# Second convolution, second norm and second feed-forward layer run by halves of the batch instead of over the whole batch

## What was changed

The batch is cut into two halves of four (A: batches 0 to 3, B: 4 to 7). A head of the second convolution becomes two half heads of half the columns; ACT copies each out of PSUM into one of 16 buffers (Y1), and DVE multiplies and sums from there. POOL makes eight half products (before: three whole ones) ahead of the gathering of rows, and the rest between and behind the gathers. All 32 half heads are convolved before the expert steps. The way back, norm 3 and the routing are then done for A alone. The experts run as 64 steps g (32 pairs for A, then 32 for B) of one up and one down; each pair's weights are loaded, and split by ACT and POOL, twice. B's multiplications and sums lie in DVE's list between A's steps 2 to 15, B's way back and norm behind steps 16 to 18, B's routing between steps 22 and 30. The shared expert and the loads of the tokens' weights are cut in two as well, and A's result is turned and stored in the middle of B's steps. The core of the diff, added lines only but for the first block:

```diff
...
-EARLY = 3
+HALVES = 2
+ROWS = LT * B // HALVES
+KVS = 8
+CBANK = (2, 3, 4, 5)
...
+        CRTH = CN[:, :, :].rearrange("p b (t c) -> p (b t) c", t=LT)
...
+        KVH = KV[:, :, :].rearrange("p u (s n) -> p (u s) n", s=HALVES)
...
+        Y1 = sb("Y1", [P, H, ROWS * PAIRS])
...
+            def product1(g):
+                n = g // H
+                if g >= KVS:
+                    pool.wait_ge(s_conv[1], g + 1 - KVS)
+                pool.tensor_tensor(pairs(KVH[:, g % KVS, :]), over_j(half_head(CRTH, n, g % H), ROWS),
+                                   over_i(half_head(CRTH, n, g % H), ROWS), ALU.mult).then_inc(s_kv[1], 1)
             pool.wait_ge(s_conv[0], H)
+            pool.wait_ge(s_crth, 1)
+            for g in range(KVS):
+                product1(g)
...
+            for b in range(4):
+                gather(b)
+            for g in range(KVS, KVS + 2):
+                product1(g)
+            rstd_of(2, range(2))
+            for b in range(4, B):
+                gather(b)
+                product1(KVS + b - 2)
+            for g in range(KVS + 6, H):
+                product1(g)
+            rstd_of(2, range(2, 4))
+            for g in range(H, 2 * H):
+                product1(g)
...
+            rstd_of(3, range(2))
+            for q in range(2):
+                low_x(q)
+            for g in range(2):
+                low(0, g + 2, g)
+            with pool.Fori(1, 9) as i:
                 for u in range(2):
+                    lows(2 * i + u, u)
+            lows(18, 0)
+            rstd_of(3, range(2, 4))
+            for g in range(19, 23):
+                lows(g, g % 2)
+            for q in range(2, 4):
+                low_x(q)
+            lows(23, 1)
+            with pool.Fori(12, NP1 - 1) as i:
+                for u in range(2):
+                    lows(2 * i + u, u)
...
+            def conv_out(g):
+                act.wait_ge(s_conv[1], g + 1)
+                if g >= H:
+                    act.wait_ge(s_red[1], g + 1 - H)
+                act.activation(Y1[:, g % H, :], bank(CBANK[g % 4]), ACT.Copy).then_inc(s_y1, 1)
...
+            for g in range(12):
+                conv_out(g)
+            normed_half(2, 0)
+            conv_out(12)
+            turned_half(2, 0, 0)
+            for g in range(13, H):
+                conv_out(g)
+            normed_half(2, 2)
+            turned_half(2, 2, 0)
+            for g in range(H, H + 8):
+                conv_out(g)
+            act.wait_ge(s_in["ws1"], 16)
+            act.activation(WSH[:, :], WS[:, :], ACT.Copy).then_inc(s_wsh, 1)
+            for g in range(H + 8, 2 * H):
+                conv_out(g)
+                if g in (H + 9, H + 11):
+                    u = (g - H - 9) // 2
+                    for part in range(2):
+                        high(part, u, u, 16)
+            normed_half(3, 0)
+            turned_half(3, 0, 6)
+            logits_half(0)
+            exps(0)
+            shared_silu(0)
+            silu(0, 0)
+            high(0, 2, 0, 32)
+            token_weights_out(0)
+            silu(1, 1)
+            high(0, 3, 1, 32)
+            shared_high(0)
+            hidden_high(0, 0)
+            hidden_high(1, 1)
+            with act.Fori(1, 9) as i:
+                for u in range(2):
+                    step(2 * i + u, u, i)
+            steps(18, 20)
+            normed_half(3, 2)
+            steps(20, 21)
+            turned_half(3, 2, 6)
+            steps(21, 22)
+            logits_half(2)
+            steps(22, 25)
+            exps(1)
+            steps(25, 27)
+            shared_silu(1)
+            steps(27, 28)
+            token_weights_out(1)
+            steps(28, 31)
+            shared_high(1)
+            steps(31, 32)
...
+            def times_query1(g):
+                dve.wait_ge(s_y1, g + 1)
+                dve.tensor_tensor(pairs(Y1[:, g % H, :]), pairs(Y1[:, g % H, :]),
+                                  over_j(half_head(VT, g // H, g % H), ROWS), ALU.mult).then_inc(s_z[1], 1)
+            def sums1(g):
+                dve.wait_ge(s_z[1], g + 1)
+                dve.tensor_reduce(half_head(OT, g // H, g % H), pairs(Y1[:, g % H, :]), AX.X, ALU.add
+                                  ).then_inc(s_red[1], 1)
+            dve.wait_ge(s_tv[2], 2)
             dve.wait_ge(s_red[0], H)
+            times_query1(0)
+            for g in range(1, H):
+                times_query1(g)
+                sums1(g - 1)
+            sums1(H - 1)
+            norm_stats(3, lambda q: add_back(1, gt[:, 2:3], q), range(2))
...
+            def step_and_head(g, h):
+                u = g % 2
+                product(g, u)
+                weighted(g, u, g // 2 + 1)
+                times_query1(h)
+                hidden_low(g, u)
+                sums1(h)
...
+            dve.wait_ge(s_tv[2], 4)
+            times_query1(H)
+            times_query1(H + 1)
+            sums1(H)
+            times_query1(H + 2)
+            sums1(H + 1)
+            sums1(H + 2)
+            for q in range(2):
                 high_x(q)
+            times_query1(H + 3)
+            sums1(H + 3)
+            best(0)
+            kept(0)
+            softmax(0)
+            shared_product(0)
+            product(0, 0)
+            product(1, 1)
+            shared_weighted(0)
+            shared_low(0)
+            for g in range(2):
+                weighted(g, g, 1)
+            times_query1(H + 4)
+            sums1(H + 4)
+            for g in range(2):
+                hidden_low(g, g)
+            times_query1(H + 5)
+            sums1(H + 5)
+            h = H + 6
+            for g in range(2, 16):
+                if g % 4 != 1 and h < 2 * H:
+                    step_and_head(g, h)
+                    h += 1
+                else:
+                    step(g, g % 2, g // 2)
+            steps(16, 18)
+            norm_stats(3, lambda q: add_back(1, gt[:, 2:3], q), range(2, 4))
+            steps(18, 22)
+            for q in range(2, 4):
+                high_x(q)
+            steps(22, 23)
+            best(1)
+            steps(23, 24)
+            kept(1)
+            steps(24, 26)
+            softmax(1)
+            steps(26, 28)
+            shared_product(1)
+            steps(28, 30)
+            shared_weighted(1)
+            steps(30, 32)
+            shared_low(1)
+            steps(32, 35)
...
+            def convolve1(g):
+                y = CBANK[g % 4]
+                pe.wait_ge(s_T[1][g % 4], 16 * (g // 4 + 1))
+                pe.wait_ge(s_kv[1], g + 1)
+                if g >= 4:
+                    pe.wait_ge(s_y1, g - 3)
+                near, far = TW[:, g % 4, 0:P], TW[:, g % 4, P:2 * P]
+                early, late = KVH[:, g % KVS, 0:4 * PAIRS], KVH[:, g % KVS, 4 * PAIRS:8 * PAIRS]
+                pe.matmul(PS[:, y, 0:4 * PAIRS], near, early, start=True, stop=True)
+                pe.matmul(PS[:, y, 4 * PAIRS:8 * PAIRS], near, late, start=True, stop=False)
+                pe.matmul(PS[:, y, 4 * PAIRS:8 * PAIRS], far, early, start=False, stop=True).then_inc(s_conv[1], 1)
...
+            def step(g, u, up_half, half, stop=False):
+                up(g + 2, u, up_half)
+                down(g, u, half, stop)
...
+            for g in range(13):
+                convolve1(g)
+            turn_normed_half(2, 0, 0)
+            for g in range(13, H):
+                convolve1(g)
+            pe.wait_ge(s_tv[2], 2)
+            turn_normed_half(2, 2, 0)
+            for g in range(H, 2 * H - 1):
+                convolve1(g)
+            back1(0)
+            convolve1(2 * H - 1)
+            keep_warm(1, WARM_LN)
+            turn_normed_half(3, 0, 6)
+            keep_warm(1, WARM_ROUTE)
+            pe.wait_ge(s_in["rw1"], 16)
+            route_half(0)
+            turn_logits_half(0)
+            pe.wait_ge(s_y1, 2 * H)
+            pe.wait_ge(s_wsl, 1)
+            shared1_up(0)
+            up(0, 0, 0)
+            turn_weights(0)
+            up(1, 1, 0)
+            up(2, 0, 0)
+            shared1_down(0)
+            down(0, 0, 0)
+            step(1, 1, 0, 0)
+            with pe.Fori(1, 8) as i:
                 for u in range(2):
+                    step(2 * i + u, u, 0, 0)
+            back1(1)
+            steps(16, 19)
+            turn_normed_half(3, 2, 6)
+            steps(19, 20)
+            route_half(2)
+            steps(20, 21)
+            turn_logits_half(1)
+            steps(21, 25)
+            shared1_up(1)
+            steps(25, 26)
+            turn_weights(1)
+            steps(26, 30)
+            for g in range(30, 32):
+                step(g, g % 2, 1, 0, g == 31)
+            up(34, 0, 1)
+            shared1_down(1)
+            down(32, 0, 1)
+            for g in range(33, 36):
+                step(g, g % 2, 1, 1)
+            last_turns(0)
+            with pe.Fori(18, NP1 - 1) as i:
+                for u in range(2):
+                    step(2 * i + u, u, 1, 1)
+            for g in range(2 * NP1 - 2, 2 * NP1):
```

(190 more changed lines are left out.)

483 lines of the change are left out of this document (214 added, 269 removed).

## The program it belongs to

```python
x = x + tanh(g_xattn[0]) * L0_xattn(layernorm(x), ...)   # long convolution of products
x = x + tanh(g_ffn[0]) * L0_ffn(layernorm(x), ...)       # 8 experts, best one, and a shared one
x = x + tanh(g_xattn[1]) * L1_xattn(ctx, ctx, layernorm(x), ssm_kernel, D, 8)
x = x + tanh(g_ffn[1]) * L1_ffn(layernorm(x), ...)       # 64 experts, top 8, and a shared one

# L1_xattn: k = v = ctx, q = the normed x; 16 heads of 8 channels
kv = einsum('bhil,bhjl->bijhl', k, v)
y = causal_convolution_over_l(kv, ssm_kernel) + kv * D     # through an FFT in the reference
out = einsum('bijhl,bhil->bjhl', y, q)

# L1_ffn, for each token: W holds the softmax of its 8 best logits, else 0
gate, up = x @ gu_w[e]                                    # for each of 64 experts, 64 wide
out = sum over e of (silu(gate) * up * W[:, e]) @ dp_w[e]
out = out + sigmoid(x @ sh_gate1_w) * ((silu(x @ sh_gate) * (x @ sh_up)) @ sh_down)
```

## The kernel as it stood

| what | us |
|---|---|
| median of 3 runs | 516.53 (516.41 to 517.12) |
| the profiled execution: its own time | 515.15 |
| the profiled execution: its span | 513.4 |
| last block of the first feed-forward layer leaves PSUM (chain) | 158.8 |
| PE starts the fourth head of the second convolution (chain) | 182.3 |
| second convolution ends, PE waits for the way back (chain) | 217.7 |
| first product of the second feed-forward layer (chain) | 236.6 |
| PE waits for the last hidden values (chain) | 501.8 to 505.5 |
| span ends | 513.4 |

### Profiler output for the unedited kernel

How to read it: one execution, slowest core, us unless ns; L and a number is a source line. 1 busy time by engine, 2 the same in 40 slices (tenths; PEclk the granted TensorE clock), 3 DMA queues, 4 the chain that set the end, 5 groups by cost and what they waited for, 6 DMA issues and landing times.

```text
span 513.4 us, 6833 instructions
## 1 busy us (share of the span) xinstructions
PE 481.8 (94%) x1933; PEld 332.5 (65%) x1934; DVE 319.6 (62%) x484; ACT 168.0 (33%) x324; POOL 185.7 (36%) x203
## 2 busy tenths in 40 slices
PE   5949999979998789998999999999999999999995
PEld 2614445445665334456878888888888888888884
DVE  3797995622222579988576565656656665665655
ACT  3500005213331320136434434433443443444341
POOL 4556714371113797643013223132222313222220
PEclk9979999999999989998999999999999999999999
DMA  7377700022231302300544343343434334342412
GB/s 229 114 248 233 255 10 3 31 92 63 84 120 61 93 22 51 112 31 2 124 114 139 81 137 101 113 125 89 136 83 139 102 112 120 94 143 78 137 41 82
DMA packets 29403, 53.19 MB, mean 104 GB/s; under 512 B 4173, under 2 KB 17517, under 8 KB 29390
## 3 DMA queue, kind: packets, MB, share of 16 engines
q1 hardware_dynamic: 19776, 38.94, 26.9%
q10 hardware_dynamic: 8126, 10.03, 6.0%
q0 software_dynamic: 1488, 4.07, 2.3%
HBM read 46.70 MB, written 6.32 MB: 103 GB/s over the span
## 4 chain that ended last, share of the span: by engine, by line
PE 78%; DVE 6%; POOL 4%; issue 2%; DMA 2%; ACT 2%; DVEq 0%; POOLq 0%; ACTq 0%
PE PS L1359 17%; PE PS L1361 17%; PE PS L1360 17%; PE PS L1272 5%; PE PS L1167 5%; PE PS L1168 5%; PE PS L1169 5%; PE PS L1290 2%; PE PS L1096 1%; POOL xsort L468 1%; POOL XS L491 1%; DVE X L801 1%; DVE stt L761 1%; DVE X L844 1%; PE PS L1125 1%
## 5 line engine op out<-in xcount | busy, mean ns | idle before, releaser
L505 POOL TENSOR_TENSOR WL<-WR,WH 128x512 fp32r<-128x512 f32 x64 | 70.4, 1102 | 197.3 <-ACT WH L663 197.3
L1359 PE MATMUL PS<-XH,WH 128*128 128x512 f32 x256 | 99.8, 390 | 0.0
L1360 PE MATMUL PS<-XL,WH 128*128 128x512 f32 x256 | 99.6, 389 | 0.0
L1361 PE MATMUL PS<-XH,WL 128*128 128x512 f32 x256 | 99.6, 389 | 0.0
L698 ACT ACTIVATE HI<-TK 128x512 fp32r<-128x512 f32 x64 | 40.4, 632 | 111.3 <-DVE TK L1032 109.3
L1032 DVE TENSOR_TENSOR TK<-SI,WB 128x512 f32<-128x512 f32 x64 | 71.0, 1110 | 6.4
L1037 DVE TENSOR_TENSOR LO<-TK,HI 128x512 fp32r<-128x512 f32 x64 | 44.3, 693 | 46.2 <-ACT HI L698 45.8
L1026 DVE TENSOR_TENSOR SI<-SI,PS 128x512 f32<-128x512 f32 x64 | 44.0, 687 | 46.2 <-ACT SI L691 44.4
L1359 PEld LDWEIGHTS PS<-XH,WH 128*128 128x128 f32 x256 | 48.0, 188 | 10.1 <-POOL WL L505 0.3
L1360 PEld LDWEIGHTS PS<-XL,WH 128*128 128x128 f32 x256 | 48.1, 188 | 10.0
L1361 PEld LDWEIGHTS PS<-XH,WL 128*128 128x128 f32 x256 | 48.0, 188 | 10.0
(11 more groups left out here) (155 smaller groups left out, 604.2 us busy)
## 6 DMA issues: line engine op xcount, KB each, us to landing
WB<-wtok SPq DMA_DIRECT2D x64, 256.0 KB, 4.3
WR<-w SPq DMA_DIRECT2D x32, 384.0 KB, 3.2
GU<-gu ACTq DMA_DIRECT2D x8, 512.0 KB, 6.0
TW<-kp SPq DMA_DIRECT2D x16, 128.0 KB, 5.6
DN<-dn ACTq DMA_DIRECT2D x8, 256.0 KB, 6.4
TW<-kp1d SPq DMA_DIRECT2D x16, 128.0 KB, 3.0
xsort<-zero ACTq DMA_DIRECT2D x1, 1920.0 KB, 9.6
XB<-xsort SPq DMA_DIRECT2D x15, 128.0 KB, 2.1
```

Of the source, the lines that this page charges most:

```text
L505: pool.tensor_tensor(WL[:, u, w], WR[:, u, w], WH[:, u, w].bitcast(F32), ALU.subtract).then_inc(s_wl[part], 1)
L1359: pe.matmul(dst, high, xh, start=start, stop=False)
L1360: pe.matmul(dst, high, xl, start=False, stop=False)
L1361: return pe.matmul(dst, low, xh, start=False, stop=stop)
```

## Measured

Change in run time: +1.9%.

The changed kernel takes 526.2 us (median of 4 runs, 524.28 to 529.97), against 516.83 us before beside it. The ratio is 1.019, with a 95% interval of 1.0132 to 1.0247: slower by 9.4 us, where 509.5 us were predicted.

The account below looks back on a forecast made before the run. PE's real work was taken to bound the kernel, broken by three stretches where the whole batch must pass a stage; 9 - 2 + 4.5 - 5 - 2 + 3 = 7.5 us gained, hence about 509.5 us, range 500 to 518.

Parts of the forecast that it names:

- Convolution: Second convolution, 16 heads: PE waits only for POOL's half products; end about 9 us sooner, less 2 for DVE's later sums.
- Way back and norm: Between convolution and shared expert: two quarters instead of four leave about 14 of 18.9 us, 4 to 5 us gained.
- Routing stall: Before the first down: about 12 us of PE work against a route of 17 or 18 us, PE stalls about 5 us.
- DVE at the limit in the steps with half heads: Ten expert steps: DVE's operations together need 4.2 us against about 4.1 us for PE's 18 matmuls, right at the limit.
- the prediction's rival: POOL's doubled splits slow DVE past PE's step while half B is interleaved, longer routing stall: about 522 us; slower 0.17.
- The interleaved stage: Expert steps with half B's work between them: with B's norm inserted, 2 us lost.
- End: Behind the last matmul: fewer operations and a shorter wait for the last hidden values give 3 us or so.

## Review

### Why the prediction was wrong

**The main cause.** The prediction added up to 7.5 us gained; the time lost is 9.4 us by the medians, and 11.6 us in the two profiled executions, by which the steps below are measured. The change was to fill the stretches in which PE waits, and it did so for half A. But half B's way back, norm and routing also have work on PE, and before this had been free, for it ran inside stretches in which PE waited anyway: in the kernel before, the chain of waits from 221.8 to 236.6 us holds operations of DVE, POOL and ACT and none of PE. Put between expert steps that are bound by PE, it costs its full length, and each place where an in-order list makes PE wait costs on top. Between products 17 and 35 of the expert steps the changed kernel took 87.3 us, the kernel before 73.4. With half B's way back, norm and routing left out (half B's steps then ran on half A's tokens) and one load moved, the stage took 75.7 us and the kernel 515.97 instead of 526.2 us. The edit takes this work off all engines; how the time is shared out is read from the traces. Of the 13.9 us, 3.9 were one late load (with that load moved alone the kernel took 522.73 us), 7.7 half B's way back, norm and routing, and 2.3 half B's shared expert, whose ten matmuls were in an earlier stage before. Of the 7.7 us some 4.3 are PE's own: 16 transposes at about 0.11 us, 1.7 us of routing products and 0.8 us of small transposes, by the trace. The rest is mostly four gaps of 0.4 to 0.8 us, in which PE waits for POOL's split of a step's weights, held up by half B's work in ACT's list.

**Convolution: predicted 7 us sooner, measured 2.4. Missed.** The prediction had PE wait only for POOL's half products between the gathers, and its sum held nothing for what DVE's multiplications do to POOL's pace. POOL's list did leave PE waiting four times (0.8 to 1.9 us, 4.6 us in sum): twice for a half product between gathers and twice for the norm of the second half of the batch. And POOL's products became slower from 195 us on, so that from 200 us on they set PE's pace: DVE now multiplies from on-chip memory and no longer from PSUM, and the two slow each other. The page of one tile of after, with the shortest, middle and longest duration in ns, shows it:

```profile
L528 POOL TENSOR_TENSOR KV<-CN x24: 1034/1481/1489, 171.1 to 214.3; 128x512 f32<-128x512 f32 x24
```

A product takes 1.03 us alone and 1.48 us beside DVE's. DVE's own multiplication goes from 0.68 to 0.93 us, and a half head took 1.45 us instead of the 1.29 us of six matmuls. The Trainium skill ("SBUF — State Buffer", "Who interferes with whom") says that a DVE instruction with two inputs in SBUF contends with a GpSimd instruction that reads SBUF. By that the convolution comes out slower than the prediction's sum, and the trace agrees that they interfere.

**Way back and norm: predicted 4.5 us gained, measured 5.1. Right.** It took 14.2 us instead of 19.3 between the last convolution and the first product of the shared expert. That POOL's subtractions ahead of the norm cost 2 us more was a theory that did not hold: with the norm put ahead of them the kernel took 528.65 us.

**Routing stall: predicted 5 us lost, measured 4.6. Right in size, with some luck.** It is 1.6 us up to product 3 and 3.0 us from there to product 17, since before had two more ups done when it began with the downs. The prediction set a way of 17 or 18 us against 12 us of work; from the first product of the shared expert to half A's first down it was 18.6 us, in which PE stood still for 6.9. That the loss is no larger comes of the 2.3 us of half B's shared expert, which left this stretch and are counted in the interleaved stage. Idle matmuls in the gaps gave back 1.8 us by the clock; but the kernel before had a fall of the clock in this stretch too (0.93 in its 24.0 us), so this is no difference between the two kernels in full. Of the wait itself the route through DRAM is the smaller part: with token weights that were ready from the start, the way from product 1 to 3 went from 16.8 to 13.8 us only.

**DVE at the limit in the steps with half heads: feared, and it did not happen.** From product 3 to 17 a step took 4.09 us (57.2 us for 14), as in the plain steps. This was also the mechanism of the prediction's rival, by which doubled splits slow DVE and with it PE. The rival named the side on which the time ended, and its 522 us is nearer to the measured 526.2 us, but the reason was another: in 28 plain steps with doubled splits the kernel lost 0.9 us, all of it work of PE (eight transposes), though the multiplication by the token weights went from 1.11 to 1.36 us on average. DVE has that much room. Only where half B's work stands in ACT's list did the splits make PE wait, in the four gaps named above; whether they would do so undoubled stays open.

**The interleaved stage: predicted 2 us lost "with B's norm inserted", measured 13.9. This is the step that failed.** "The change adds no matmul columns" was true and misled: the sum counted what the waits gave back and not that the work inside them became dear.

**End: predicted 3 us gained, measured 0.3.** The 3.7 us before the last hidden values in the chain of before (501.8 to 505.5) were not idle: a piece of the chain that is not PE's does not mean that PE stood still. PE still had the down of the step before to do, and stood still for 1.1 us. It does so for 1.1 us after the change too.

**The sum.** Between 7.5 us gained and 11.6 us lost lie 19.1 us: 11.9 in the interleaved stage, 4.6 in the convolution, 2.7 at the end and 0.9 of half A's last transposes, less 0.6 and 0.4 in the way back and the routing. The terms taken from the 516.53 us of before give 509.0 us, not 509.5; that changes nothing.

### What to carry to other kernels

Before work is taken out of a stretch in which the bounding engine waits, list what that engine does in the stretch: it was free there and costs its full length wherever that engine is the bound. Only the difference between the wait that goes and the work that must move is gained. Where several in-order lists are interleaved, follow each load back through the list that issues it: a load behind one that waits for step 29 can't serve an operation that stands directly behind step 29. And count a wait of some us of PE for more than its length, since the clock may fall behind it: here 6.9 us of waits cost 1.8 us more.

### What the runs showed of the hardware that was not expected

- A fall of the clock is not tied to the kernel alone. Behind nearly the same gap near 110 us the granted clock fell to 1.2 GHz for 6.8 us in one profiled execution, for 3.4 us in four others and not at all in three, and so it moved the time by up to 3.3 us. The profiled executions of two kernels can't be compared to a few us without a look at this.
- DVE's and POOL's operations on SBUF slow each other without excluding each other for their full length. Here a product of 1.03 us and a two-input multiplication of 0.68 us would make 1.71 us in turn (1.61 us by the distance at which each follows its like when it has no neighbour, 1.00 and 0.61 us), and the pace was 1.45 us for both together, so they overlap in part. Which part, no run shows. The Trainium skill ("SBUF — State Buffer", "SBUF: two separate sides") has whichever starts first hold the shared ports for the whole instruction; here the two differ, and the measurement decides.
